# Value projections of all heads moved into the weight decode, with four weight evictions, the mask and the reciprocal of the heads changed

### What is the reference?

```python
xn = _layernorm(x, axis=-1)
x = x + attn(xn, W_Q, W_K, W_V, W_O, ...) + ffn(xn, lut, gate_idx, up_idx, down_idx)

# attn: 16 heads of 128, causal
q = einsum('bpd,hde->bphe', xn, W_Q) + b_Q     # k and v alike; q and k rotated
scores = where(causal, einsum('bqhd,bkhd->bhqk', q, k) / ATTN_SCALE, 0)
max_v = max(abs(scores)); sgn = sign(scores)
attn_w = sgn * exp(sgn * scores - max_v)
attn = attn_w / (sum(abs(attn_w)) + 1e-06)
z = einsum('bkhd,bhqk->bqhd', v, attn)
out = einsum('bqhd,hdm->bqm', z, W_O) + b_O

# ffn: w = lut[idx];  down(silu(gate(xn)) * up(xn)), hidden width 688
```

### Which lines change?

In `front_block` four heads at a time get their value weights loaded, split into an upper part (ScalarE) and a lower part (GpSimd), and multiplied with every tile of 128 rows: 64 tiles of 128 x 512, each of one matmul for the bias and six for the product, evicted by ScalarE (five after the candidates of each piece) and stored in a DRAM scratch `v_scr`. All four chunks of the feed-forward now follow the decode. In `heads_block` the value projections, their transposes and their evictions are gone, and SyncE loads each unit's values from `v_scr`. Of the twelve evictions of transposed weights a unit, four go from VectorE to ScalarE. GpSimd masks by an affine condition on the position instead of a multiply by a triangle, and the two reciprocals a unit become one, with the addition ahead of it on GpSimd.

```diff
 front_block
+            def values(n):            # tensor
+                q, t = n // T, n % T
+                if t == 0:
+                    pe.wait_ge(wvlo_done, q + 1)
+                    pe.wait_ge(vb_done, q + 1)
+                if n >= 4:
+                    pe.wait_ge(vout_done, n - 3)
+                r = slice(t * P, (t + 1) * P)
+                o = down[:, n % 4, :]
+                pe.matmul(o, ones_v[0:64, :], vb[0:64, q % 2, :], start=True, stop=False)
+                for kt in range(KT):
+                    pe.matmul(o, xt_hi[:, kt, r], wv_hi[:, q % 2, kt, :], start=False, stop=False)
+                    pe.matmul(o, xt_hi[:, kt, r], wv_lo[:, q % 2, kt, :], start=False, stop=False)
+                    last = pe.matmul(o, xt_lo[:, kt, r], wv_hi[:, q % 2, kt, :], start=False, stop=(kt == KT - 1))
+                last.then_inc(val_done, 1)
...
+            def values(n):            # scalar
+                act.wait_ge(val_done, n + 1)
+                if n >= 4:
+                    act.wait_ge(v_stored[n % 4], 16 * (n // 4))
+                act.activation(v_out[:, n % 4, :], down[:, n % 4, :], ACT.Copy).then_inc(vout_done, 1)
...
             for m, (off, cols) in enumerate(PIECES):
-                if m < G:
-                    for kt in range(KT):
-                        xt_upper(KT * m + kt)
-                if m + 1 < len(PIECES):
-                    candidates(m + 1)
-                act.wait_ge(sel_done, 7 * (m + 1))
-                act.activation(w_hi[:, off:off + cols], candidate(m, 0, cols),
-                               ACT.Copy).then_inc(whi_done, 1)
-
-                if 0 <= m - FIRST < IT:
-                    hidden(0, m - FIRST)
-            for c in range(1, G):
+                for j in range(ACT_CANDS):
+                    candidate_of(m, j)
+                    if j:
+                        if done % T == 4 and done // T + 1 < NG:
+                            value_weights(done // T + 1)
+                        values(done)
+                        done += 1
+                if m:
+                    off, cols = PIECES[m - 1]
+                    act.wait_ge(sel_done, 7 * m)
+                    act.activation(w_hi[:, off:off + cols], candidate(m - 1, 0, cols),
+                                   ACT.Copy).then_inc(whi_done, 1)
...
+            for c in range(G):
                 for i in range(IT):
                     hidden(c, i)
...
+            def store_values(n):      # sync
+                q, t = n // T, n % T
+                sp.wait_ge(vout_done, n + 1)
+                sp.dma_start(v_scr[t, :, q * VW:(q + 1) * VW], v_out[:, n % 4, :]).then_inc(v_stored[n % 4], 16)
...
 heads_block
+        TR_ACT = [3, 6, 8, 10]
+        TR_DVE = [j for j in range(TJ[QT]) if j not in TR_ACT]
...
+            def load_values(w):       # sync
+                if (w + -2).exists():
+                    sp.wait_ge(pv_done, (w + -2).count(2, 2))
+                sp.dma_start(v[:, w.batch, :, :], v_scr[w.batch * QT:(w.batch + 1) * QT, :,
+                             w.head() * DH:(w.head() + 1) * DH].rearrange("t p n -> p t n")
+                             ).then_inc(v_in[w.batch], 16)
...
-                    pool.tensor_tensor(a, a, tri[:, :], ALU.mult).then_inc(mask_done, 1)
+                    pool.affine_select(a, a, [[-1, P]], ALU.is_ge, 0.0, 0, 1).then_inc(mask_done, 1)
...
+                def denominators(d):  # gpsimd
...
+                    pool.wait_ge(sum_done, w.count(8, 8))
+                    pool.tensor_scalar(den_eps[:, w.batch, :], den[:, w.batch, :], 1e-6, None,
+                                       ALU.add).then_inc(dene_done, 1)
...
-                project(1, V0); transposes(0, 3); output(-1, 0); score(0, 7); output(-1, 1)
-                transposes(0, 4); values_transpose(1, 0); project(1, V1); score(1, 0); transposes(0, 5)
-                output(-1, 2); transposes(0, 6); score(1, 1); values_transpose(1, 1); output(-1, 3)
+                transposes(0, 3); output(-1, 0); score(0, 7); output(-1, 1)
+                transposes(0, 4); score(1, 0); transposes(0, 5)
+                output(-1, 2); transposes(0, 6); score(1, 1); output(-1, 3)
                 transposes(0, 7)
```

More of the change, by code:

```diff
@@ L89, in front_block @@
     WCOLS = 2 * WG + IT * D
+    NG = H // 4
+    VW = 4 * DH
+    MV = 2 * KT * DH
+    NV = NG * T
     with ExitStack() as ctx:
@@ L114, in front_block @@
         w_lo = sb("f_w_lo", [P, WCOLS], F32R)
+        ones_v = sb("f_ones_v", [P, P], F32R)
+        vb_raw = sb("f_vb_raw", [P, VW])
+        vb = sb("f_vb", [P, 2, VW], F32R)
+        with nc.sbuf_tensor("f_raw_v", [P, KT, VW], F32) as raw_v, \
+                nc.sbuf_tensor("f_wv_hi", [P, 2, KT, VW], F32R) as wv_hi, \
+                nc.sbuf_tensor("f_wv_lo", [P, 2, KT, VW], F32R) as wv_lo, \
+                nc.sbuf_tensor("f_v_out", [P, 4, VW], F32) as v_out:
+            pass
         sg = sb("f_sg", [P, 2, CH])
@@ L128, in front_block @@
         lut_in = sem("f_lut_in")
+        rawv_in = sem("f_rawv_in")
+        vbraw_in = sem("f_vbraw_in")
         stats_done = sem("f_stats_done")
@@ L137, in front_block @@
         bo_done = sem("f_bo_done")
+        zeroed = sem("f_zeroed")
+        ones_done = sem("f_ones_done")
+        wvhi_done = sem("f_wvhi_done")
+        wvlo_done = sem("f_wvlo_done")
+        vbhi_done = sem("f_vbhi_done")
+        vb_done = sem("f_vb_done")
+        val_done = sem("f_val_done")
+        vout_done = sem("f_vout_done")
+        v_stored = [sem(f"f_v_stored{i}") for i in range(4)]
         dlut_done = sem("f_dlut_done")
@@ L169, in _, with load_values @@
         def _(sp):
-            sp.dma_start(lut_sb[:, :], lut[0, :].partition_broadcast(P)).then_inc(lut_in, 16)
             x_v = x.rearrange("(g t p) d -> g p t d", p=P, t=TG)
-            for g in range(G):
+            def load_values(q):
+                wait(sp, wvlo_done, q)
+                for i in range(4):
+                    sp.dma_start(raw_v[:, :, i * DH:(i + 1) * DH],
+                                 w_qkv[4 * q + i, :, MV:MV + KT * DH].rearrange("p (k n) -> p k n", k=KT)
+                                 ).then_inc(rawv_in, 16)
+                wait(sp, vb_done, q)
+                sp.wait_ge(zeroed, 1)
+                for row in (0, 32):
+                    sp.dma_start(vb_raw[row:row + 1, :], w_qkv[4 * q:4 * q + 4, :, MV + KT * DH + 2]
+                                 .rearrange("h n -> (h n)").unsqueeze(0),
+                                 allow_slow_non_contiguous=True).then_inc(vbraw_in, 16)
+            sp.dma_start(acc[:, 0:TG, :], x_v[0]).then_inc(x_in[0], 16)
+            sp.dma_start(acc[:, TG:2 * TG, :], x_v[1]).then_inc(x_in[1], 16)
+            load_values(0)
+            for g in range(2, G):
                 sp.dma_start(acc[:, g * TG:(g + 1) * TG, :], x_v[g]).then_inc(x_in[g], 16)
+            sp.wait_ge(ones_done, 2)
             sp.dma_start(bo[:, :], b_o[0, :].partition_broadcast(P)).then_inc(bo_in, 16)
-            sp.wait_ge(xn_done, G)
+            def store_values(n):
+                q, t = n // T, n % T
+                sp.wait_ge(vout_done, n + 1)
+                sp.dma_start(v_scr[t, :, q * VW:(q + 1) * VW], v_out[:, n % 4, :]).then_inc(v_stored[n % 4], 16)
+            for n in range(NV):
+                if n % T == 0 and n // T + 1 < NG:
+                    load_values(n // T + 1)
+                store_values(n)
             load_first_head(sp)
+            for i in range(4):
+                sp.wait_ge(v_stored[i], 16 * NV // 4)
         @block.scalar
         def _(act):
+            act.dma_start(lut_sb[:, :], lut[0, :].partition_broadcast(P)).then_inc(lut_in, 16)
             act.dma_start(ident[:, :], ident_d).then_inc(ident_in, 16)
@@ L183, in _, with roots @@
                 act.dma_start(idx_sb[:, a:b], idx[:, a:b]).then_inc(idx_in[i], 16)
-            for g in range(G):
+            def roots(g):
                 act.wait_ge(var_done, g + 1)
@@ L188, in _, with upper @@
                                ACT.Sqrt).then_inc(std_done, 1)
[L190 to L196, removed]
-                cols = PIECES[m][1]
[L199 to L209, removed]
+            def upper(g):
+                for n in range(KT * g, KT * (g + 1)):
+                    kt = n % KT
+                    act.wait_ge(xt_tr, n + 1)
+                    act.activation(xt_hi[:, kt, g * CH:(g + 1) * CH], xtb[n % 4][:, :],
+                                   ACT.Copy).then_inc(xt_hi_done, 1)
@@ new lines, in value_weights @@
+            def value_weights(q):
+                act.wait_ge(rawv_in, 64 * (q + 1))
+                if q >= 2:
+                    act.wait_ge(val_done, T * (q - 1))
+                act.activation(wv_hi[:, q % 2, :, :], raw_v[:, :, :], ACT.Copy).then_inc(wvhi_done, 1)
+                act.wait_ge(vbraw_in, 32 * (q + 1))
+                act.activation(vb[0:64, q % 2, :], vb_raw[0:64, :], ACT.Copy).then_inc(vbhi_done, 1)
+            def values(n):
```

(231 more changed lines are left out.)

93 lines of the change are left out of this document (36 added, 57 removed).

### What does the profiler show before the change?

How to read it: one execution, slowest core, us unless ns; L and a number is a source line. 1 busy time by engine, 2 the same in 40 slices (tenths; PEclk the granted TensorE clock), 3 DMA queues, 4 the chain that set the end, 5 groups by cost and what they waited for, 6 DMA issues and landing times. The chain is left out here.

```text
span 1371.7 us, 20965 instructions
## 1 busy us (share of the span) xinstructions
PE 1227.6 (89%) x6466; PEld 979.6 (71%) x6466; DVE 1060.7 (77%) x2384; ACT 842.1 (61%) x1692; POOL 983.3 (72%) x930
## 2 busy tenths in 40 slices
PE   1257987899999999999999999999999999856976
PEld 1136875687878777788777778787877778635876
DVE  5984215789888888888888888888888888658633
ACT  2663323777777676777777677777767677725421
POOL 2563325988888888888888888888888887616442
PEclk9977997999999999999999999999999999978788
DMA  5000000000000000000000000000000000020001
GB/s 179 0 1 1 0 1 12 17 1 17 1 17 1 17 16 1 17 1 16 1 16 15 3 17 1 16 1 16 1 16 16 2 5 1 1 96 1 1 16 46
DMA packets 11740, 20.74 MB, mean 15 GB/s; under 512 B 1392, under 2 KB 8048, under 8 KB 11632
## 3 DMA queue, kind: packets, MB, share of 16 engines
q1 hardware_dynamic: 11056, 17.14, 3.9%
q10 hardware_dynamic: 576, 2.26, 0.4%
HBM read 17.30 MB, written 2.10 MB: 14 GB/s over the span
## 5 line engine op out<-in xcount | busy, mean ns | idle before, releaser
L770 POOL TENSOR_TENSOR a_g<-a_g,a_e 128x128 f32<-128x128 f32 (+7 forms) x256 | 365.2, 1427 | 52.2 <-ACT a_e L649 50.3
L640 ACT ACTIVATE a_g<-a_scores 128x128 f32<-128x128 f32 (+7 forms) x256 | 166.0, 649 | 174.5 <-PE a_scores L79 123.6
L991 PE MATMUL a_bank<-a_wt,a_v 128*128 128x512 f32 (+3 forms) x768 | 266.4, 490 | 2.3 <-DVE a_wt L873 1.3
L649 ACT ACTIVATE a_e<-a_e,a_nmax 128x128 f32<-128x128 f32 (+7 forms) x256 | 197.2, 770 | 88.1 <-DVE a_nmax L834 88.1
L873 DVE COPY a_wt<-a_bank 128x512 f32<-128x512 f32 (+3 forms) x384 | 208.9, 551 | 21.8 <-PE a_bank L974 18.4
L991 PEld LDWEIGHTS a_bank<-a_wt,a_v 128*128 128x128 f32 x768 | 139.7, 191 | 101.2 <-issue 80.8
L824 DVE CUSTOM_DVE_ANT_0 a_e<-a_scores,a_g 128x128 f32<-128x128 f32 (+7 forms) x256 | 189.9, 751 | 11.1 <-POOL a_g L762 6.4
L853 DVE SCALAR_TENSOR_TENSOR a_rot_b<-a_bank,a_bias,a_sin 64x512 f32<-64x512 f32 x256 | 192.1, 750 | 3.7
L974 PE MATMUL a_bank<-ident,a_g 128*128 128x128 f32 x1152 | 184.9, 274 | 6.9 <-DVE a_z_lo L892 3.3
L777 POOL TENSOR_TENSOR a_rot_a<-a_rot_a,a_rot_b 128x512 f32<-128x512 f32 x128 | 164.8, 1287 | 24.5 <-DVE a_rot_b L853 24.5
L762 POOL TENSOR_TENSOR a_g<-a_g,a_tri 128x128 f32<-128x128 f32 x256 | 117.5, 459 | 84.9 <-ACT a_g L640 83.9
(11 more groups left out here) (194 smaller groups left out, 2493.7 us busy)
## 6 DMA issues: line engine op xcount, KB each, us to landing
a_raw<-in_w_qkv SPq DMA_DIRECT2D x16, 385.5 KB, 3.0
acc<-in_x SPq DMA_DIRECT2D x4, 512.0 KB, 12.1
a_raw_o<-in_w_o SPq DMA_DIRECT2D x16, 128.0 KB, 3.0
out<-acc SPq DMA_DIRECT2D x8, 256.0 KB, 2.2
f_idx<-in_idx ACTq DMA_DIRECT2D x2, 688.0 KB, 6.7
f_idx<-in_idx ACTq DMA_DIRECT2D x1, 768.0 KB, 9.8
b_w_in<-in_w_in SPq DMA_DIRECT2D x1, 768.0 KB, 4.4
b_w_raw<-in_w_fc SPq DMA_DIRECT2D x1, 640.0 KB, 7.1
```

What stands on the lines that cost most here:

```text
L640: act.activation(g[:, j % 4, 0:(j + 1) * P], scores[j % 2][:, 0:(j + 1) * P], ACT.Sign).then_inc(sign_done, 1)
L649: act.activation(r, r, ACT.Exp, bias=nmax[:, w.batch, t:t + 1], scale=1.0).then_inc(exp_done, 1)
L770: pool.tensor_tensor(a, a, e[:, t % 4, 0:(t + 1) * P], ALU.mult).then_inc(mult_done, 1)
L991: last = pe.matmul(bank[:, a:CH], v[:, w.batch, k, :], wt[c][:, k, a:CH], start=(k == 0), stop=(k == 4 * c + 3))
```

### What were the times without the change?

| | |
|---|---|
| time, median of 3 runs | 1374.12 us (1373.16 to 1374.39) |
| profiled execution | 1373.98 us, span 1371.7 us |
| TensorE matmul busy | 1227.6 us, 89% |
| VectorE busy | 1060.7 us, 77% |
| GpSimd busy | 983.3 us, 72% |
| ScalarE busy | 842.1 us, 61% |
| mean granted TensorE clock | 0.956 |

### What was predicted before the run?

TensorE was taken to pace the heads, with GpSimd close behind, and ScalarE's evictions the front's decode. The sum was 1374 - 84 (heads) + 32 (front) = 1322 us, 8 times in 10 within 1286 to 1358.

### What happened to the run time?

Slower: a run takes 2.1% more time than it did.

The changed kernel takes 1402.45 us (1401.15 to 1403.1, 4 runs) against 1373.64 us of the kernel before in the same comparison: a ratio of 1.021, 95% interval 1.0192 to 1.0227. It is slower by about 29 us.

A forecast was written before the change was run, and what follows sets the result against it.

The forecast's parts named there:

- 84 us won in the heads: Heads: 2.7 us less a unit, over some 31 units, gives 84 us.
- 32 us lost in the front: Front: longer decode pieces and the first feed-forward chunk no longer overlapping the decode, together charged at 32 us.
- seven 512-column matmuls: Front's decode: 64 value tiles of seven such matmuls each take 98 us of TensorE, which was half idle there before.
- 8 to 8.5 us a piece instead of 6.5: Front's decode: ScalarE's five evictions beside six candidates, about 7.5 us with the upper half, make a chained piece this long.
- the feed-forward's first chunk: Front: this chunk no longer overlaps the decode, charged at 15 us.
- 27.8 us a unit: Heads: time of a unit after the change, 2.7 us less than the 30.5 us before.
- 27.1 us forecast: Heads: TensorE's need a unit after losing twelve value matmuls (2.6 us) and eight transposes of about 0.1 us each.
- allowance of 0.7 us for new waits: Heads: some gain returns as waits with GpSimd close behind, so a unit takes 27.8 us where TensorE needs about 27.1.
- The engine that I feared, GpSimd: Heads: GpSimd keeps about 26 us a unit, close behind TensorE, if the positional mask costs 459 ns like the multiply.
- ScalarE swaps four evictions for four: Heads: ScalarE gives up four evictions a unit and takes four others, while VectorE falls to about 23.5 us.
- The other side that I named: Mask costs 0.9 us, GpSimd 29.5 us a unit, heads give only 30 us, front 40 us longer: 1384 us; slower 0.10.

### Why was the prediction wrong?

The forecast was 1322 us, from 84 us won in the heads and 32 us lost in the front. The kernel took 1402.45 us. Measured at the split of the first head's output weights, right behind the front, the front lost 66 us, and the heads behind it won 40 us. So of the 80 us by which the forecast was off, about 44 lie in the heads and about 34 in the front. (A unit below is one head of one batch in the heads; a piece is one of the twelve parts in which the front decodes its table weights.)

**The main cause of the slower kernel, the largest loss that an edit took away without leaving work out, is the bias matmul of each value tile, which uses 64 rows of the array between matmuls of 128 rows.** The prediction priced a tile as "seven 512-column matmuls", 98 us for 64 tiles, as though a step cost the same whatever its shape. In the trace such steps are 0.23 us, but the step into the 64-row matmul is 0.32 us and the two behind it are 0.43 and 0.34 us, so a tile takes 2.02 us. With nothing changed but the bias matmul on 128 rows, the added rows of the bias zeros, a tile took 1.63 us and the kernel 1375.13 us instead of 1402.45 us. That alone takes 27.3 us of the 28.8 us by which the change was slower. The Trainium skill's TensorEngine Tiling (Array Packing), section Key Properties, says that changing the tiling mode drains TensorE, and its section Available Configurations lists 64 rows as a mode of its own. The trace agrees with a cost at the change, 0.4 us for the way there and back; that it is a drain no run here shows by itself.

**The front, step by step.** The prediction let ScalarE pace the decode, at 8 to 8.5 us a piece instead of 6.5, and put TensorE's value work into its idle time. It charged 15 us for the feed-forward's first chunk, which no longer overlaps the decode, and nothing for the decode's start; its terms add up to 33 to 39 us, of which it charged 32. The traces show, in us:

| stretch of the front | before | as changed | bias on 128 rows | one matmul a tile |
|---|---|---|---|---|
| to the first candidate of the decode | 25.5 | 40.7 | 39.8 | 36.7 |
| from there to the last lower part of a piece | 93.3 | 119.9 | 101.5 | 89.0 |
| from there to the first head's split | 85.3 | 109.9 | 107.8 | 110.1 |
| whole front | 204.1 | 270.5 | 249.1 | 235.8 |

In the decode it was TensorE that set the pace. Busy throughout, it does five tiles of 2.02 us a piece, and a piece took 10.1 us, against 7.6 us before (not 6.5). ScalarE's evictions were not what made the decode longer: with one matmul a tile, which leaves out the bias, the lower parts and half of the depth and keeps every eviction, the decode took 89.0 us, less than before. The late first chunk was priced too low: the feed-forward behind the decode took 103 us instead of 83, and the stretch in the last row of the table grew by 25 us. And a term was missing. The changed kernel finishes the upper parts of all normalised rows on ScalarE before the first candidate, and the third group of rows arrives behind the loads of the first value weights, so the decode starts 15 us later. No run here takes that start away by itself. So even with 128 rows for the bias the front lost 45 us, where the terms forecast 33 to 39: the decode then grew by 8 us against 18 to 24 forecast, the stretch behind it by 22 against 15, and the start by 14 against nothing.

**"27.8 us a unit" is the step with the largest miss.** The heads took 29.23 us a unit, and 1.43 us over the 31 units of the forecast is 44 us. TensorE's own work was priced well: 27.1 us forecast, and 185.88 of 200 us busy in units of 29.23 us is 27.2 us. The allowance of 0.7 us for new waits was too small. These waits measured 2.0 us as the change was made and 1.4 us with the four evictions back on VectorE (190.47 of 200 us busy in units of 28.78 us). The engine that I feared, GpSimd, was not the reason: the positional mask took 296 ns where I had put the 459 ns of the multiply, and GpSimd needs 24.5 us a unit. Moving TensorE's last output product ahead of a score that waits moved the wait to ScalarE's evictions and won nothing (1400.61 us). What sets the remaining 1.4 us a unit is open; the trace shows most of it as TensorE waiting for VectorE's magnitudes, and no run here isolates that.

**"ScalarE swaps four evictions for four" was counted as no change.** In busy time it is none. But an eviction releases a bank that TensorE needs next, and ScalarE works three times between a score and its weight (sign, exponential and sum), in one fixed order with the evictions. With the four evictions back on VectorE the kernel took 1386.32 us, 16.1 us less, a unit 28.78 us instead of 29.23 us, and TensorE's once-a-unit wait of 0.6 us for ScalarE's eviction was gone. VectorE rose from 160.8 to 178.5 us busy in 200 us and still the unit became shorter: here an idle share did not tell which engine could take more work.

**The two losses are independent.** With the bias on 128 rows and the evictions on VectorE, the kernel took 1359.25 us, 0.9909 of the kernel before (0.9887 to 0.9931). What is left of the change, the values moved out of the heads together with the mask and the reciprocal, was good for about 1%, and two details of it cost 3%. No run parts the values from the mask and the reciprocal.

**The other side that I named** was a mask at twice its price. It did not happen; the mask was cheaper than the multiply. The way to the slower side that came true was not among those I weighed.

### What carries over to other kernels?

A matmul with fewer rows among full ones isn't priced by its columns: look at the starts of its neighbours, and if the steps around it are longer, pad its rows with zeros up to the shape of the rest. When evictions go to an engine with idle time, ask which wait that engine's fixed order ends, since its busy share doesn't say. And work moved into an idle stretch is free only as far as nothing else waits for that stretch's end, and only if it doesn't delay the stretch's start.

### What did the runs show of the hardware?

A matmul of 64 rows and 512 columns between matmuls of 128 rows cost about 0.4 us more than one of 128 rows, spread over three steps (0.32, 0.43 and 0.34 us against 0.23 us, at a granted clock of 1.00).

GpSimd's mask by position took 296 ns on 128 x 128, against 459 ns for the multiply with a triangle.

With one value matmul a tile TensorE waited between matmuls, and the granted clock stood at 0.50, the 1.2 GHz level, from 40 to 120 us; with seven a tile it was 1.00 from 60 us on, at the same place in the program.
